# Two more field pairs spread by TensorE instead of DMA, in a recommender's interaction layers

**Profile.** How to read it: one execution, slowest core, us unless ns; L and a number is a source line. 1 busy time by engine, 2 the same in 40 slices (tenths; PEclk the granted TensorE clock), 3 DMA queues, 4 the chain that set the end, 5 groups by cost and what they waited for, 6 DMA issues and landing times.

```text
span 1824.2 us, 23564 instructions
## 1 busy us (share of the span) xinstructions
PE 1586.2 (87%) x6584; PEld 690.7 (38%) x6584; DVE 1154.8 (63%) x992; ACT 704.1 (39%) x966; POOL 784.1 (43%) x631
## 2 busy tenths in 40 slices
PE   0799889969998979698989798899897997999998
PEld 0333333323333323233323232333232332887886
DVE  2376777656867766568676677677766777344442
ACT  1343434333343434234434343344343432445443
POOL 6728282637382735454545554455555112000000
PEclk9899999989999989898989898999998998999999
DMA  4799999979999989899999999899998996223231
GB/s 85 167 235 209 223 211 228 214 176 212 231 219 213 220 192 214 182 208 225 209 219 210 215 215 218 204 214 218 230 216 203 215 235 157 88 92 99 92 98 47
DMA packets 132283, 344.73 MB, mean 189 GB/s; under 512 B 30131, under 2 KB 50899, under 8 KB 132183
## 3 DMA queue, kind: packets, MB, share of 16 engines
q1 hardware_dynamic: 118936, 337.23, 79.1%
q0 software_dynamic: 13312, 7.06, 3.1%
HBM read 337.14 MB, written 7.04 MB: 189 GB/s over the span
## 4 chain that ended last, share of the span: by engine, by line
PE 44%; POOL 29%; issue 13%; DMA 9%; ACT 3%; DVE 1%; POOLq 0%; SPq 0%; ACTq 0%; DVEq 0%
POOL emb L432 23%; PE y L627 16%; PE bc L740 14%; PE xn L621 10%; DMA emb<-table,idx_stage 7%; POOL r L447 3%; POOL r L450 2%; PE bc L607 1%; DMA xb<-x_rows 1%; POOL sum L452 1%; PE bc L614 1%; ACT halves L780 1%; PE bc L599 1%; PE bc L590 1%; ACT r L799 1%
## 5 line engine op out<-in xcount | busy, mean ns | idle before, releaser
L545 DVE TENSOR_TENSOR xb<-xb,xk 128x1024 f32<-128x1024 f32 x576 | 743.3, 1319 | 233.9 <-DMA xb<-x_rows 193.0
L432 POOL DMA_INDIRECT emb<-table,idx_stage x416 | 523.6, 1259 | 152.3 <-issue 137.9
L627 PE MATMUL y<-xb,w2s 128*64 128x512 f32 x2304 | 556.5, 609 | 4.9 <-ACT r L803 4.9
L621 PE MATMUL xn<-sq,w1s 128*128 128x512 f32 x768 | 400.9, 663 | 121.2 <-ACT r L799 111.4
L545 DVE TENSOR_TENSOR hp<-bc,xk 128x1024 f32<-128x1024 f32 x256 | 301.2, 1218 | 197.4 <-PE bc L607 191.6
L621 PEld LDWEIGHTS xn<-sq,w1s 128*128 128x128 f32 x768 | 148.9, 208 | 318.4 <-issue 187.5
L797 ACT ACTIVATE xk<-xn,bias 64x512 f32<-64x512 f32 x128 | 87.4, 683 | 447.7 <-PE xn L621 304.5
L627 PEld LDWEIGHTS y<-xb,w2s 128*64 128x64 f32 x2304 | 150.2, 138 | 285.6 <-issue 266.9
L447 POOL TENSOR_TENSOR r<-r 128x512 f32<-128x512 f32 x96 | 131.3, 1375 | 293.7 <-ACT r L803 269.6
L793 ACT ACTIVATE sq<-bc 128x1024 f32<-128x1024 f32 x192 | 183.0, 1027 | 170.9 <-PE bc L614 143.8
L627 PE MATMUL y<-hp,w2s 128*64 128x512 f32 x1024 | 242.5, 594 | 0.0
(11 more groups left out here) (63 smaller groups left out, 1052.5 us busy)
## 6 DMA issues: line engine op xcount, KB each, us to landing
xb<-x_rows SPq DMA_DIRECT2D x1152, 256.0 KB
w_raw<-W SPq DMA_DIRECT2D x32, 448.0 KB, 3.1
w_raw<-W SPq DMA_DIRECT2D x16, 512.0 KB, 3.2
emb<-table,idx_stage POOLq DMA_INDIRECT x416
x_rows<-deep_t SPq DMA_DIRECT2D x16, 384.0 KB
w_raw<-W SPq DMA_DIRECT2D x8, 256.0 KB, 2.6
hp<-select SPq DMA_DIRECT2D x2, 512.0 KB, 4.9
x_rows<-deep_t SPq DMA_DIRECT2D x16, 45.0 KB
```

The source lines that it names most:

```text
L432: nc.gpsimd.indirect_dma_start(out=emb[:, m, :], out_offset=None, in_=table, in_offset=bass.IndirectOffsetOnAxis(ap=idx_stage[:, m:m + 1], ...
L545: nc.vector.tensor_tensor(product(n)[:, :], x[:, :], xk[sl % 2][:, :], ALU.mult).then_inc(multiplied, 1)
L621: last = nc.tensor.matmul(xn[:, :], w1s[:, k, :], sq[k][:, cols], start=(k == 0), stop=(k == K1 - 1))
L627: last = nc.tensor.matmul(y2[H * c:H * c + H, :], w2s[:, ORDER[n], :], src[:, c * CHUNK:(c + 1) * CHUNK], start=(n == 0), stop=(n == PAIRS ...
```

**Timings so far.**

- time, median of 3: 1829.8 us (1819.85 to 1834.06)
- profiled execution: 1826.01 us, span 1824.2 us
- TensorE busy: 1586.2 us (87%)
- VectorE busy: 1154.8 us (63%)
- ScalarE busy: 704.1 us (39%)
- GpSimd busy: 784.1 us (43%)
- main DMA queue: 337.23 MB, 79.1% of 16 engines' span

**Reference program.**

```python
def _xdeepfm(sparse, dense, ...):               # B = 2048 rows, M = 26 fields, E = 32 numbers each
    emb = tables[feat_idx, sparse]              # (B, 26, 32), tables of 1250 rows
    linear_out = lin_sparse_w[feat_idx, sparse].sum(-1) + dense @ lin_dense_w
    x0 = emb
    xk = emb
    res = []
    for w, bb in ((conv1_w, conv1_b), (conv2_w, conv2_b)):
        h = xk.shape[1]
        hp = jnp.einsum('bhd,bmd->bhmd', xk, x0).reshape(-1, h * M, E)
        xn = jax.nn.sigmoid(jnp.einsum('oi,bid->bod', w, hp) + bb[None, :, None])   # 128 rows out
        half = xn.shape[1] // 2
        xk = xn[:, :half]
        res.append(xn[:, half:])
    cin_feat = jnp.concatenate(res, axis=1).sum(-1)
    cin_out = (cin_feat @ cin_w + cin_b)[:, 0]
    deep_x = jnp.concatenate([emb.reshape(-1, M * E), dense], axis=-1)
    h1 = jnp.tanh(deep_x @ W1 + b1)             # 1024
    h2 = jnp.tanh(h1 @ W2 + b2)                 # 512
    h3 = jnp.tanh(h2 @ W3 + b3)                 # 256
    deep_out = (h3 @ deep_w + deep_b)[:, 0]
    return linear_out + cin_out + deep_out + bias[0]
```

**Change tried.** Seven pairs are spread by DMA and six by TensorE; the six are places 2, 3, 5, 6, 8 and 9 in the order of the products, filled in three groups of two, the second between `first` 1 and products 2 to 4, the third ahead of products 5 to 8. The field pairs are put in a new order, so that the two pairs of a group still lie in different partition groups. GpSimd does the fold of the first layer's last step before it waits for the dense turn and starts the next tile's gathers, and it gathers in parts of 12, 6, 4 and 4 fields instead of 4, 6, 6, 6 and 4. The dense turn is two fills of 4 and 3 blocks in two slots, each with its copy on ScalarE.

```diff
--- before.py
+++ after.py
@@ -42,9 +42,8 @@
 PART = 16
 
 
-ORDER = [1, 2, 3, 4, 5, 6, 0, 7, 8, 9, 10, 11, 12]
-BY_PE = (6, 7, 11, 12)
-ORDER[11], ORDER[4] = ORDER[4], ORDER[11]
+ORDER = [3, 10, 0, 7, 4, 1, 8, 11, 2, 9, 5, 12, 6]
+BY_PE = (2, 3, 5, 6, 8, 9)
 assert sorted(ORDER) == list(range(PAIRS))
 BY_DMA = tuple(n for n in range(PAIRS) if n not in BY_PE)
 
@@ -56,15 +55,18 @@
     ("of_last", (9, 10, 11, 12)),
     ("fill", (("T", 0),)),
     ("first", 0),
-    ("fill", (6, 7)),
-    ("of_this", (0, 1, 2, 3)),
+    ("fill", (2, 3)),
+    ("of_this", (0, 1)),
     ("first", 1),
-    ("fill", (11, 12)),
-    ("of_this", (4, 5, 6, 7, 8)),
+    ("fill", (5, 6)),
+    ("of_this", (2, 3, 4)),
+    ("fill", (8, 9)),
+    ("of_this", (5, 6, 7, 8)),
 )
 LEFT = STEP_WORK[1][1]
 
 SL_DEEP = 2
+DEEP_PARTS = range(0, 4), range(4, KD)
 SLOTS = 3
 PRO_FILLS = 6
 DUMPS = 2
@@ -78,7 +80,7 @@
     if ahead == 0 and sl >= STEPS - 2:
         fills = [use for use in fills if not is_t(use)]
     if sl == SL_DEEP and ahead > 0:
-        fills = fills + [("D", 0)]
+        fills = fills + [("D", 0), ("D", 1)]
     return fills
 
 
@@ -88,6 +90,10 @@
 
 def is_t(use):
     return isinstance(use, tuple) and use[0] == "T"
+
+
+def is_d(use):
+    return isinstance(use, tuple) and use[0] == "D"
 
 
 def is_product(use):
@@ -118,7 +124,7 @@
 
 
 
-AHEAD = 4, 10, 16
+AHEAD = 12, 18
 assert AHEAD[-1] <= M
 
 
@@ -364,7 +370,7 @@
 
 
             def dump(t):
-                sp.wait_ge(deep_copied, t + 1)
+                sp.wait_ge(deep_copied, t * 2 + 2)
                 hold()
                 cols = bass.ds(t * P, P)
                 sp.dma_start(x0_rows[bass.ds(t, 1), 0:(KD - 1) * P, :].rearrange("t (k p) b -> p (t k) b", p=P),
@@ -463,11 +469,11 @@
                 stage(t + 1)
 
             free_emb(0, 3)
-            gather(range(AHEAD[2]))
+            gather(range(AHEAD[1]))
 
             def tile(t, is_first, ahead):
                 if ahead > 0:
-                    gather(range(AHEAD[2], M - 4))
+                    gather(range(AHEAD[1], M - 4))
                 if not is_first:
                     add_up(t - 1, STEPS - 1, r2, r2_step, y2_read, 1, sum2)
                 if ahead > 0:
@@ -477,15 +483,13 @@
                     make_low(t + 1)
                 add_up(t, 1, r2, r2_step, y2_read, 1, sum2)
                 add_up(t, 2, r1, r1_step, xn_read, 2, sum1)
-                if ahead > 1:
-                    free_emb(t + 1, filled_by(t, SL_DEEP, ("D", 0), ahead))
-                    gather(range(AHEAD[0]))
                 add_up(t, 3, r1, r1_step, xn_read, 2, sum1)
                 if ahead > 1:
-                    gather(range(AHEAD[0], AHEAD[1]))
+                    free_emb(t + 1, filled_by(t, SL_DEEP, ("D", 1), ahead))
+                    gather(range(AHEAD[0]))
                 add_up(t, 2, r2, r2_step, y2_read, 1, sum2)
                 if ahead > 1:
-                    gather(range(AHEAD[1], AHEAD[2]))
+                    gather(range(AHEAD[0], AHEAD[1]))
 
             over_tiles(pool, tile)
             add_up(TILES - 1, STEPS - 1, r2, r2_step, y2_read, 1, sum2)
@@ -592,11 +596,11 @@
                                             idr[:, :], start=True, stop=True)
                 last.then_inc(filled, 1)
 
-            def turn_deep(slot):
+            def turn_deep(slot, ks):
                 rows = emb[:, 0:M, :].rearrange("p m e -> p (m e)")
-                for k in range(KD):
+                for at, k in enumerate(ks):
                     n = min(P, M * ROW - k * P)
-                    last = nc.tensor.transpose(bc[slot][0:n, k * P:(k + 1) * P], rows[:, k * P:k * P + n], idf[:, :])
+                    last = nc.tensor.transpose(bc[slot][0:n, at * P:(at + 1) * P], rows[:, k * P:k * P + n], idf[:, :])
                 last.then_inc(filled, 1)
 
 
@@ -643,7 +647,7 @@
                 elif is_t(held):
                     pe.wait_ge(x0t_copied, s + 3)
                 else:
-                    pe.wait_ge(deep_copied, t + 2)
+                    pe.wait_ge(deep_copied, t * 2 + (3 + held[1]))
 
             def fill(t, sl, use, ahead):
                 slot = slot_of(sl, use, ahead)
@@ -659,17 +663,17 @@
                         pe.wait_ge(low_made, t * 2 + 4)
                     turn_x0(slot, (sl + 2) % STEPS)
                 else:
-                    turn_deep(slot)
+                    turn_deep(slot, DEEP_PARTS[use[1]])
 
             pe.wait_ge(sel_rounded, 3)
             pe.wait_ge(low_made, 2)
             turn_x0(0, 0)
             turn_x0(1, 1)
-            turn_deep(2)
+            turn_deep(2, range(KD))
             for k in range(K1):
                 pe.wait_ge(x0t_copied, min(k + 1, 2))
                 if k == 2:
-                    pe.wait_ge(deep_copied, 1)
+                    pe.wait_ge(deep_copied, 2)
                 spread_sum(k, k, x0t[0])
             pe.wait_ge(w1_step, 7)
             pe.wait_ge(squared, K1)
@@ -711,9 +715,10 @@
                         for n in LEFT:
                             pe.wait_ge(multiplied, multiplied_by(s, n))
                             contract(n)
-                    if ("D", 0) in there:
-                        slot_free(t, sl, ("D", 0), is_first, ahead)
-                        fill(t, sl, ("D", 0), ahead)
+                    for use in there:
+                        if is_d(use):
+                            slot_free(t, sl, use, is_first, ahead)
+                            fill(t, sl, use, ahead)
 
             over_tiles(pe, tile)
 
@@ -782,11 +787,14 @@
             def copy_x0(slot, sl):
                 nc.scalar.activation(x0t[sl][:, :], bc[slot][:, 0:CHUNK], ACT.Copy).then_inc(x0t_copied, 1)
 
-            def copy_deep(slot, t):
+            def copy_deep(slot, t, ks, at):
                 cols = bass.ds(t * P, P)
-                nc.scalar.activation(deep_t[:, 0:KD - 1, cols], bc[slot][:, 0:(KD - 1) * P].rearrange("p (k b) -> p k b", b=P),
-                                     ACT.Copy)
-                nc.scalar.activation(deep_t[0:LAST_E, KD - 1, cols], bc[slot][0:LAST_E, (KD - 1) * P:KD * P],
+                src = bc[slot][:, at * P:(at + len(ks)) * P].rearrange("p (k b) -> p k b", b=P)
+                return nc.scalar.activation(deep_t[:, ks[0]:ks[-1] + 1, cols], src, ACT.Copy)
+
+            def copy_deep_last(slot, t, at):
+                cols = bass.ds(t * P, P)
+                nc.scalar.activation(deep_t[0:LAST_E, KD - 1, cols], bc[slot][0:LAST_E, at * P:(at + 1) * P],
                                      ACT.Copy).then_inc(deep_copied, 1)
 
             def square(k, slot):
@@ -810,7 +818,8 @@
             act.wait_ge(filled, 3)
 
             act.wait_ge(w1_step, 7)
-            copy_deep(2, 0)
+            copy_deep(2, 0, range(KD - 1), 0).then_inc(deep_copied, 1)
+            copy_deep_last(2, 0, KD - 1)
             for k in range(K1):
                 act.wait_ge(filled, 3 + k + 1)
                 square(k, k)
@@ -849,7 +858,10 @@
                             read_xn((sl + 1) % 2, (sl + 1) % STEPS, what)
                     if ("D", 0) in there:
                         act.wait_ge(filled, filled_by(t, sl, ("D", 0), ahead))
-                        copy_deep(slot_of(sl, ("D", 0), ahead), t + 1)
+                        copy_deep(slot_of(sl, ("D", 0), ahead), t + 1, DEEP_PARTS[0], 0).then_inc(deep_copied, 1)
+                        act.wait_ge(filled, filled_by(t, sl, ("D", 1), ahead))
+                        copy_deep(slot_of(sl, ("D", 1), ahead), t + 1, DEEP_PARTS[1][:-1], 0)
+                        copy_deep_last(slot_of(sl, ("D", 1), ahead), t + 1, KD - 1 - DEEP_PARTS[1][0])
 
             over_tiles(act, tile)
```

**Outcome.** Change in run time: -2.9%.

The changed kernel takes 1769.24 us (median of 4, 1765.37 to 1780.34) against 1825.66 us (median of 4, 1819.85 to 1834.06): a ratio of 0.9705, 95% interval 0.9649 to 0.9761. It is faster, by 56 us where 117 were forecast, and lies 1 us above the range.

The account below looks back on a forecast made before the run. After the change TensorE was taken as the bound, at 20.8 us a step. Idle time -120, slow clock -40 and added spreads +43 made -117: 1,830 - 117 = 1,713 us, range 1,655 to 1,768.

Parts of the forecast that it names:

- The direction and the reason named first: Step loop: faster by over 1% at 0.90; TensorE's 111 us wait for ScalarE's first-layer read is mostly the gathers' landing.
- TensorE's idle time: In the step loop: about 180 us idle, 60 left for late gathers and tighter PSUM rotation, so -120 us.
- The clock term: Behind each stall in the loop: the slow clock costs about 2.5 us a tile, booked as -40 us.
- The added spreads: On TensorE: 256 more spread matmuls at 0.17 us each, +43 us.
- The way to the other side: Mid-step: spreads wait for products, VectorE for spreads; 23.1 us a step, 1,855 us; slower by over 1% given 0.04.

**Why the prediction missed its range.**

**The main cause.** The kernel before was held by two limits, one behind the other. The first is GpSimd: from the dense turn on it issues 26 gathers at 1.53 to 1.59 us each, folds in between, and ScalarE copies the gathered rows ahead of the first-layer read that TensorE needs. The second is the DMA engines at a share of 0.95. The change cut the second hard (share 0.78, VectorE's wait for rows 185.8 to 0.7 us) and the first only in part (TensorE's wait for ScalarE's read 111.4 to 74.9 us). So it gained 56 us. With six of 26 gathers left out, the changed kernel took 1666.7 us and had no such stall: the late gathers still cost some 100 of its 1769 us. The kernel before with the fold moved alone took 1775.7 us, so two more pairs on TensorE (with the new order and the dense turn in two parts) added about 6 us of gain to it, no more than the spread; nearly the same exchange with six gathers left out on both sides was worth 72 us (1738.7 against 1666.7).

**Where the gain of the larger part went.** Set beside the kernel with the fold moved alone, the changed kernel has TensorE 42.7 us less idle (160.0 against 202.7) and 31.2 us busier (1603.8 against 1572.6). With six gathers left out on both sides the same step takes 82.6 us off the idle time (170.2 to 87.6) and adds 11.5 us of busy time (1567.7 to 1579.2). The traces show two things that the late gathers take. ScalarE's wait for the landing fell a little between the first two (82.0 to 75.2 us), but TensorE's waits behind it rose (57.4 to 72.7), because the new order gives TensorE two products instead of four to contract meanwhile. And the lower clock came behind 12 stalls instead of 7, at 24.9 us instead of 13.9. No run has the new order alone, so its part is read from the traces and not isolated.

**The direction and the reason named first were right.** The forecast said that TensorE's wait for ScalarE's read of the first layer comes from the gathers' landing, and that moving the fold shortens it. With the fold moved alone the kernel took 1775.7 us, a ratio of 0.9722 (0.9656 to 0.9788), and the changed kernel with the fold put back took 1792.2. Part of the fold's price went another way than forecast: ScalarE's read also waited for the fold itself, which cost TensorE 12 of its 111 us before, and 19 us in the changed kernel with the fold put back.

**The step that failed: TensorE's idle time, -120 us forecast, -78.0 measured.** The forecast put the idle time in the loop at 180 us, from one window of 250 us, and left 60 of it, with "a few us" of lateness in a tile. Over the whole loop it was 167.7 us before (60 to 1510 us) and 92.7 after (60 to 1449 us). The profile shows 75 us of waits for ScalarE's read there, 12 of them of 4.7 us and more. The arithmetic to see it was at hand. In before, a gather's 1.59 us (busy and gap) times 26 is 41 us, and with folds and staging the last issue ends 53.0 us after the dense turn begins; ScalarE copies the rows at 60.1 us and was ready for them at 51.6 (means of 14 tiles). In the changed kernel the copy comes at 53.3 us, 6.7 earlier, as the forecast had it. But ScalarE is ready at 48.0, because the steps between take only 20.0 us each: the deadline moved forward by 3.6 us too, and the wait shrank only from 8.5 to 5.4 us a tile. The forecast moved the chain and not the deadline, and it did not see that the new order lets more of the same lateness through to TensorE.

**The clock term, -40 us forecast, about -10 measured, failed as well.** It assumed that shorter stalls bring the clock back. TensorE's contraction behind a stall of over 2 us took 4.3 to 5.5 us instead of 2.84, 16 times before and 12 times after, each time: 34.6 us too much before, 24.9 after. So 40 us was more than the whole price of the lower clock in the kernel before. The stalls in question shrank from 6.6 us in the mean to 6.0 and were still followed by the lower clock. TensorE's busy time with and without the late gathers gives the same price for the changed kernel (1603.8 against 1579.2, 24.6 us). A wait of 0.95 us left the clock at 1.00 and the contraction at 2.84 us. In these traces the clock's share came back where a stall was gone, not where it was shorter.

**The added spreads, +43 us forecast, measured +32.** TensorE's pair spreads went from 65.2 to 97.3 us for 256 more matmuls, 0.125 us each and not 0.17. The estimate took the price of matmuls of 64 rows; those of 32 rows run four abreast. The timeline has four of them in 0.51 us, where one takes 496 ns. The Trainium skill, page "TensorEngine Tiling (Array Packing)", section "Key Properties", says that different tiles of the array can execute matmuls in parallel; the trace agrees, by the same 0.51 us. The busy total moved by +17.6 us where spreads and clock together were forecast at +3; spreads and clock as measured make +22, and the small rest is not assigned.

**The way to the other side did not come.** The counter-case was that TensorE and VectorE would stand in turn for the three PSUM slots. TensorE waited 2.0 us for VectorE's products at its fills in the whole loop. VectorE did wait for spreads, 419.8 us, but it has the room: with the stalls gone it did its part in steps of 20.0 us.

What stays open: why GpSimd's chain is not the same in every tile. In the changed kernel's tile that stalls TensorE for 0.95 us, 5 of 26 gathers take over 1.4 us on GpSimd and not 9, as in most tiles; in the tile that stalls it for 11 us, GpSimd stands for 8.1 us ahead of one gather (at 699 us) with no wait in the profile. The traces don't say what decides either: single gathers take 0.94 us or 1.9 us, in runs of one to three.

**What to carry to other kernels.**

For each wait that ends last, write the chain behind it as a sum and set it against the moment at which its result is wanted, after the change: when the steps between get shorter, the deadline moves too. Where two limits lie close together, relief of the second shows fully only when the first is gone; here nearly the same exchange was worth about 6 us with the late gathers and 72 without. Look also at what a new order leaves for an engine to do while it waits. Count the stalls that will vanish wholly, not the microseconds they lose, before booking a gain from the clock.

**What the runs showed of the hardware.**

An indirect gather of 128 rows of 132 bytes costs GpSimd 1.53 to 1.59 us with its gap, whether the DMA engines stand at 0.95 (1.59) or 0.78 (1.53): the traffic is not what paces it. What comes behind the last issue does depend on it: 7.0 us to ScalarE's copy at 0.95, 4.8 us at 0.78. Four selection matmuls of 32 rows on different partition groups take 0.51 us together, about the time of one.
